# Dealing the dense node groups anew over the stages of a four-layer GNN kernel, and DRAM tables with contiguous rows per partition

**Profiler page.** One profiled execution on the slowest core, in us unless ns is written; L12 is line 12 of the kernel. 1 busy time (PEld: TensorE's weight loads), 2 busy tenths in 40 slices (PEclk: granted clock), 3 DMA queues, 4 the chain that ended last, 5 costly groups with the idle time before them and its releaser, 6 DMA issues. The chain is left out here.

```text
span 4090.0 us, 67788 instructions
## 1 busy us (share of the span) xinstructions
PE 3233.0 (79%) x24692; PEld 2877.2 (70%) x24692; DVE 2791.3 (68%) x3563; ACT 2406.6 (59%) x3788; POOL 2375.0 (58%) x2125
## 2 busy tenths in 40 slices
PE   5968799968999687887869966887978878688552
PEld 5967677747777576776869965776668768577452
DVE  6958688857888566886845557786238867588431
ACT  0038699957888476775746623775548744577210
POOL 5774487736665137752256743774547742676476
PEclk9979899989999898998979988998989989899866
DMA  2353377746665675549858868554955579555541
GB/s 68 93 152 101 130 253 250 244 159 197 216 215 179 200 214 183 192 151 260 231 176 249 251 202 277 181 191 148 278 186 184 176 217 321 177 189 169 170 152 55
DMA packets 676524, 780.76 MB, mean 191 GB/s; under 512 B 73823, under 2 KB 529201, under 8 KB 676280
## 3 DMA queue, kind: packets, MB, share of 16 engines
q1 hardware_dynamic: 595320, 667.11, 50.8%
q0 software_dynamic: 62720, 101.20, 9.7%
q10 hardware_dynamic: 18240, 9.18, 0.7%
HBM read 467.64 MB, written 312.10 MB: 191 GB/s over the span
## 5 line engine op out<-in xcount | busy, mean ns | idle before, releaser
L1290 POOL DMA_INDIRECT ring<-level,idx_lvl x784 | 855.7, 1091 | 472.9 <-issue 329.7
L424 DVE TENSOR_REDUCE small<-buf 128x7 f32<-128x896 f32 x560 | 600.3, 1082 | 368.6 <-ACT buf L357 307.5
L290 PE MATMUL psum<-center,buf 128*128 128x128 f32 x5880 | 754.1, 285 | 92.4 <-ACT buf L352 51.6
L290 PEld LDWEIGHTS psum<-center,buf 128*128 128x128 f32 x5880 | 715.8, 199 | 158.1 <-issue 67.1
L281 PE MATMUL psum<-ident,buf 128*128 128x128 f32 x4312 | 592.0, 284 | 256.8 <-DVE buf L418 94.9
L281 PEld LDWEIGHTS psum<-ident,buf 128*128 128x128 f32 x4312 | 497.4, 146 | 319.0 <-issue 112.1
L385 ACT ACTIVATE buf<-psum,cols 128x896 f32<-128x896 f32 x560 | 593.6, 1097 | 84.3 <-PE psum L281 84.1
L357 ACT ACTIVATE buf<-psum 128x896 f32<-128x896 f32 x420 | 384.1, 918 | 271.4 <-PE psum L290 267.0
L418 DVE TENSOR_TENSOR buf<-psum,small 128x896 f32<-128x896 f32 x448 | 475.3, 1084 | 42.9 <-ACT small L377 40.5
L1912 DVE TENSOR_TENSOR buf<-psum,extra 128x896 f32<-128x896 f32 x168 | 182.5, 1086 | 259.0 <-PE psum L1787 132.7
L445 DVE SCALAR_TENSOR_TENSOR buf<-buf 128x896 f32<-128x896 f32 x252 | 271.8, 1088 | 80.8 <-ACT buf L385 77.6
(11 more groups left out here) (197 smaller groups left out, 6301.4 us busy)
## 6 DMA issues: line engine op xcount, KB each, us to landing
level<-buf SPq DMA_DIRECT2D x280, 448.0 KB, 4.0
extra<-sums SPq DMA_DIRECT2D x168, 448.0 KB, 4.4
buf<-level SPq DMA_DIRECT2D x168, 448.0 KB
sums<-extra SPq DMA_DIRECT2D x140, 448.0 KB, 4.8
buf<-in_x_dram SPq DMA_DIRECT2D x112, 448.0 KB, 4.2
out_dram<-buf SPq DMA_DIRECT2D x112, 448.0 KB, 2.5
extra<-match SPq DMA_DIRECT2D x101, 448.0 KB
ring<-match SPq DMA_DIRECT2D x39, 448.0 KB
```

What stands on the lines that cost most here:

```text
L290: mm = pe.matmul(ps(j)[:, at], B(j, k)[:, at], m, start=not bias, stop=not bias or last_of_bank(t))
L424: step(dve.tensor_reduce(small[:, j, 4 if last else 0, :], wide(B(j, 5 if last and not source else 2)), AX_X, ALU.add))
L1290: pool.indirect_dma_start(out=rows[IN[j]][:, k * P:(k + 1) * P], out_offset=None, in_=table, in_offset=bass.IndirectOffsetOnAxis(ap=idx_lv ...
```

**Starting point.**

- median of 3 runs: 4099.7 us (4094.15 to 4102.9)
- profiled execution: time, span: 4091.69 us, 4090.0 us
- PE, PEld busy: 3233.0 us (79%), 2877.2 us (70%)
- DVE busy: 2791.3 us (68%)
- ACT busy: 2406.6 us (59%)
- POOL busy: 2375.0 us (58%)
- mean granted TensorE clock: 0.924
- DMA: 676524 packets, 780.76 MB, mean 191 GB/s; under 2 KB 529201

**Reference program.**

```python
h = x + segment_sum(norm[:, None] * x[src], dst)          # twice, with layer norm and elu
x = _layernorm(x + elu(layernorm(h) * gamma + beta))
msg = relu(obj[src] + rel + obj[dst])                     # relational layer, over edge_attr
x = _layernorm(x + relu(segment_sum(msg, dst)))
x = _layernorm(x + sage(relu(sage(x))))                   # mean of neighbours, x @ W_self.T + agg @ W_neigh.T + b
x = _layernorm(x + segment_sum(x[src] * norm, dst))       # LightGCN
```

**Modification.** The 112 dense groups are dealt anew. `BESIDE` holds for each level the iterations (of 4 dense groups) and the edge groups per iteration.

| stage | dense groups before | after |
|---|---|---|
| first part | 12 | 8 |
| level 0 | 28 in 7 iterations, 4 edge groups each | 16 in 4, 7 each |
| levels 1, 3, 4, 5, each | 16 in 4 iterations, 7 edge groups each | 20 in 5, 6 each (the last has 4) |
| level 2 | 8 | 8 |

Level 0 takes the plan that the other four had; these get a new one. The `join` add of level 0 moves from GpSimd to VectorE. The edge groups rotate through 4 input and 3 output buffers by their number. The tables in DRAM (`src_x`, `dst_x`, `level1` to `level5`) hold a group as (p k), not (k p), so that a partition's 7 rows are one contiguous 3584 bytes; the indices of the level gathers are recomputed for this by some small VectorE operations, once. The diff, without the text of the plans:

```diff
--- before.py
+++ after.py
@@ -40,7 +40,7 @@
 LO = 256
 NBUF = 6
 JOINED = (0, 1, 5)
-BESIDE = {0: (7, 4), 1: (4, 7), 3: (4, 7), 4: (4, 7), 5: (4, 7)}
+BESIDE = {0: (4, 7), 1: (5, 6), 3: (5, 6), 4: (5, 6), 5: (5, 6)}
 RELATIONAL_DENSE = 8
 DST_INFO = {2: (0, 66), 3: (66, 130), 4: (130, 196)}
 RELATIONAL_PLAN = (
...
@@ -166,12 +166,13 @@
 class Places:
 
 
-    def __init__(self, plan, n, names, once=()):
+    def __init__(self, plan, n, names, once=(), edges=("", 0, 0)):
         self.order = []
         for tick in range(n + 1):
             for _, name, j, late in plan.events:
                 it = tick - late
-                if 0 <= it < n and (name in names or (name in once and it == n - 1)):
+                if 0 <= it < n and (name in names or (name in once and it == n - 1)
+                                    or (name == edges[0] and it * edges[1] + j < edges[2])):
                     self.order.append((name, it, j))
         self.index = {key: i for i, key in enumerate(self.order)}
 
@@ -581,7 +582,7 @@
 
         def edge_rows(ap, g):
 
-            return ap[bass.ds(g * GW, GW), :].rearrange("(k p) d -> p k d", p=P)
+            return ap[bass.ds(g * GW, GW), :].rearrange("(p k) d -> p k d", p=P)
 
 
         with ExitStack() as ctx:
@@ -662,7 +663,7 @@
                 pool.affine_select(out=upper[:, :], in_=ones_sq[:, :], compare_op=ALU.is_gt, fill=0.0, base=0,
                                    pattern=[[1, P]], channel_multiplier=-1).then_inc(pool_done, 1)
                 pool.iota(iota_i[:, :], [[1, HI]], base=0, channel_multiplier=0).then_inc(pool_done, 1)
-                pool.iota(edge_no_i[:, :], [[P, ET]], base=0, channel_multiplier=1).then_inc(pool_done, 1)
+                pool.iota(edge_no_i.rearrange("p (g k) -> p g k", k=G), [[GW, NG], [1, G]], base=0, channel_multiplier=G).then_inc(pool_done, 1)
                 pool.memset(eps_t[:, 0:1], EPS).then_inc(pool_done, 1)
                 pool.memset(eps_t[:, 1:2], EPS * EPS).then_inc(pool_done, 1)
 
@@ -773,7 +774,7 @@
 
 
         DENSE = -(-N // GW)
-        DENSE_IT = 3
+        DENSE_IT = 2
         SRC_IT = EP // ROWS
         assert SRC_IT * ROWS == EP
         assert (DENSE_IT + sum(n for n, _ in BESIDE.values())) * US + RELATIONAL_DENSE == DENSE
@@ -1097,6 +1098,10 @@
             sem = phase_semaphores(nc, ctx, "")
 
             v, a = sem("wt_dve"), sem("wt_act")
+            SEVENTH = 2 ** 16 // G + 1
+            assert all(t * SEVENTH >> 16 == t // G and t * SEVENTH < 2 ** 24 for t in range(ET))
+            at_i = ctx.enter_context(nc.sbuf_tensor("at_i", [P, 3, ET], I32))
+            at_f = ctx.enter_context(nc.sbuf_tensor("at_f", [P, 2, ET], F32))
             block = ctx.enter_context(nc.Block())
             out_src, in_src, first_src = info[:, 0, :, 2], info[:, 0, :, 1], info[:, 0, :, 0]
 
@@ -1109,15 +1114,36 @@
 
                 dve.tensor_scalar(tmp[:, 2, :], in_src, 0.5, None, ALU.is_gt).then_inc(v, 1)
                 dve.tensor_scalar(edge_no[:, :], edge_no[:, :], float(EP), None, ALU.add).then_inc(v, 1)
-                dve.wait_ge(v, 5)
+                dve.tensor_copy(at_i[:, 0, :], first_src).then_inc(v, 1)
+                dve.wait_ge(v, 6)
                 dve.tensor_tensor(starts[:, :], starts[:, :], dstP[:, :], ALU.add).then_inc(v, 1)
+
+                dve.tensor_scalar(at_i[:, 1, :], at_i[:, 0, :], P - 1, None, ALU.bitwise_and).then_inc(v, 1)
+                dve.tensor_scalar(at_i[:, 2, :], at_i[:, 0, :], P.bit_length() - 1, None, ALU.logical_shift_right
+                                  ).then_inc(v, 1)
+                dve.wait_ge(v, 9)
+                dve.tensor_copy(idx_out[:, :], starts[:, :]).then_inc(v, 1)
+                dve.tensor_copy(at_f[:, :, :], at_i[:, 1:3, :]).then_inc(v, 1)
+                dve.wait_ge(v, 11)
+                dve.scalar_tensor_tensor(out=first_src, in0=at_f[:, 0, :], scalar=float(G), in1=at_f[:, 1, :],
+                                         op0=ALU.mult, op1=ALU.add).then_inc(v, 1)
+                dve.tensor_scalar(at_f[:, 1, :], at_f[:, 1, :], float(SEVENTH), None, ALU.mult).then_inc(v, 1)
+                dve.wait_ge(v, 13)
+                dve.tensor_copy(at_i[:, 0, :], at_f[:, 1, :]).then_inc(v, 1)
+                dve.wait_ge(v, 14)
+                dve.tensor_scalar(at_i[:, 0, :], at_i[:, 0, :], 16, None, ALU.logical_shift_right).then_inc(v, 1)
+                dve.wait_ge(v, 15)
+                dve.tensor_copy(at_f[:, 0, :], at_i[:, 0, :]).then_inc(v, 1)
+                dve.wait_ge(v, 16)
+                dve.scalar_tensor_tensor(out=first_src, in0=at_f[:, 0, :], scalar=float(GW - G), in1=first_src,
+                                         op0=ALU.mult, op1=ALU.add).then_inc(v, 1)
+                dve.wait_ge(v, 17)
                 dve.tensor_tensor(first_src, first_src, edge_no[:, :], ALU.subtract).then_inc(v, 1)
-                dve.wait_ge(v, 7)
-                dve.tensor_copy(idx_out[:, :], starts[:, :]).then_inc(v, 1)
+                dve.wait_ge(v, 18)
                 dve.tensor_tensor(first_src, first_src, tmp[:, 2, :], ALU.mult).then_inc(v, 1)
-                dve.wait_ge(v, 9)
+                dve.wait_ge(v, 19)
                 dve.tensor_tensor(first_src, first_src, edge_no[:, :], ALU.add).then_inc(v, 1)
-                dve.wait_ge(v, 10)
+                dve.wait_ge(v, 20)
                 dve.tensor_copy(idx_lvl[:, :], first_src).then_inc(v, 1)
                 dve.wait_ge(a, 2)
                 dve.tensor_tensor(w_gcn[:, :], tmp[:, 0, :], wP[:, :], ALU.mult).then_inc(v, 1)
@@ -1172,34 +1198,22 @@
     match_dram, sums_dram, node_rows, NG = (env[k] for k in ("match_dram", "sums_dram", "node_rows", "NG"))
     edge_rows = env["edge_rows"]
     N_IT, EDGES = BESIDE[level]
-    assert NG == N_IT * EDGES
+    assert (N_IT - 1) * EDGES < NG <= N_IT * EDGES
     edge_stages = dict.fromkeys(("gask", "weigh", "gsum", "gcopy", "ends"), EDGES)
-    edge_stages.update(dict.fromkeys(("carry1", "carry2", "carry3", "carry4", "carry5"), 1))
-    PLAN = Plan(BESIDE_PLANS[EDGES], others=edge_stages)
+    carries = dict.fromkeys(("carry1", "carry2", "carry3", "carry4", "carry5"), 1)
+    PLAN = Plan(BESIDE_PLANS[min(level, 1)], others={**edge_stages, **carries})
     ahead = [n for l, (n, _) in BESIDE.items() if l < level]
     base = (env["DENSE_IT"] + sum(ahead)) * US + (RELATIONAL_DENSE if level > 2 else 0)
-    if EDGES == 7:
-        IN, IN_BACK, IN_USES = [0, 1, 2, 0, 1, 2, 3], [4, 4, 4, 3, 3, 3, 7], [2, 2, 2, 1]
-        OUT, OUT_BACK, OUT_USES = [0, 1, 0, 1, 0, 1, 2], [3, 3, 2, 2, 2, 2, 7], [3, 3, 1]
-    else:
-        IN, IN_BACK, IN_USES = [0, 1, 2, 3], [4] * 4, [1] * 4
-        OUT, OUT_BACK, OUT_USES = [0, 1, 0, 1], [2] * 4, [2, 2, 0]
-
-    def in_use(it, p):
-
-        return it * IN_USES[IN[p]] + IN[:p + 1].count(IN[p])
-
-    def out_use(it, p):
-        return it * OUT_USES[OUT[p]] + OUT[:p + 1].count(OUT[p])
+    IN, OUT = 4, 3
 
     def wide(ap):
         return ap.rearrange("p (k d) -> p k d", d=P)
 
-    places = Places(PLAN, N_IT, (*Chain.LAST_READ, "gsum"), once=("carry1",))
+    places = Places(PLAN, N_IT, Chain.LAST_READ, once=("carry1",), edges=("gsum", EDGES, NG))
 
     with ExitStack() as ctx:
         sem = phase_semaphores(nc, ctx, f"_{level}")
-        chain = Chain(env, sem, "b", PLAN, N_IT, dve_joins=level > 0, places=places,
+        chain = Chain(env, sem, "b", PLAN, N_IT, dve_joins=True, places=places,
                       others=lambda pe, *key: wait_others(pe, *key))
         carry = Carry(nc, env, sem, ctx, level, places.at("carry1", N_IT - 1, 0))
         gathered, match_in = ([sem(f"{n}{b}") for b in range(4)] for n in ("gathered", "b_match_in"))
@@ -1239,18 +1253,20 @@
 
             def body(stage, it, j):
                 n = EDGES * it + j
+                if stage in edge_stages and n >= NG:
+                    return
                 if stage == "gask":
-                    wait(sp, summed, n + (1 - IN_BACK[j]))
-                    sp.dma_start(match[IN[j]], match_dram[bass.ds(n, 1)].rearrange("a p w -> (a p) w")
-                                 ).then_inc(match_in[IN[j]], 16)
+                    wait(sp, summed, n + 1 - IN)
+                    sp.dma_start(match[n % IN], match_dram[bass.ds(n, 1)].rearrange("a p w -> (a p) w")
+                                 ).then_inc(match_in[n % IN], 16)
                     if level == 0:
-                        sp.dma_start(wide(rows[IN[j]]), edge_rows(table, n)).then_inc(gathered[IN[j]], 16)
-                        if not (first(it) and j < 2):
+                        sp.dma_start(wide(rows[n % IN]), edge_rows(table, n)).then_inc(gathered[n % IN], 16)
+                        if n >= 2:
                             keep(n - 2)
                 elif stage == "ends":
                     sp.wait_ge(copied, n + 1)
-                    sp.dma_start(sums_dram[bass.ds(n, 1)].rearrange("a p w -> (a p) w"), sums[OUT[j]]
```

(39 more changed lines are left out.)

**Outcome.** The edit saved 0.94% of the run time.

The changed kernel takes 4062.77 us (median of 4 runs, 4054.86 to 4064.49) against 4100.97 us: the ratio is 0.9906, with a 95% interval of 0.9888 to 0.9924. It is faster by 38 us, or 0.9%; forecast were 100 us, and 4062.8 us lies outside the range of 3945 to 4048 us.

The account below looks back on a forecast made before the run. It took the gather to bound level 1 and the dense groups level 0; -142 (level 0) - 52 (first part) + 112 (gather levels) + 2 (indices) - 20 (tables) = -100 gave 4000 us; predicted 3998, range 3945 to 4048.

Parts of the forecast that it names:

- The four gather levels: Levels 1, 3, 4 and 5: four more dense groups each make a level about 332 us, +28 us each, +112 in all.
- Level 0: With 16 dense groups it becomes a stage like level 1, 450 - 304 us less, minus a few for table traffic: -142 us.
- The first part: Loses one iteration of four dense groups at about 14 us each: -52 us, if the source chain starts that much earlier.
- the index arithmetic: Recomputing the level gathers' indices for the new table layout adds 2 us.
- The flat tables: Same bytes in a seventh of the packets: at most 19 us in level 4's update, -20 us for all updates.
- The strongest other way: Gather levels pay 16 us a dense group (+256), first part saves nothing: 4214 us; chance of any slower result 0.05.

**Why the prediction was close in four terms and wrong in one.**

The main cause of the outcome: a dense group costs about the same wherever it stands, so moving 16 of them from the front into the gather levels gives back nearly all that it takes. The first part and level 0 lost 16 groups and 201.5 us (46.7 + 154.8), 12.6 us a group. Levels 1, 3, 4 and 5 gained 16 groups and 185.3 us, 11.6 us a group. The difference, 16 us, and 20 us that the updates got shorter with the flat tables are the 37 us of the two spans; the medians differ by 38 us.

**The four gather levels, forecast +28 us each, measured +43 to +48.5.** This is the step that failed. It held that the gather, 272 us of the 304 us that it looked at, carried the level, so that four more groups would find room beside it, and it sized the level after as VectorE's work, 276 us, over a share of 87%, plus some 15 us for filling and draining. The work was nearly right: VectorE was busy 282 us in the 366 us of level 1. The idle time was not. The first add of a dense group comes 62 us into the level, the update starts 17 us after the last add, and VectorE stands idle for 57 us of the 126 us at the two ends of the level, not 15. Its busy share of the whole level was 77% (282 / 366), and 74% before (234 / 317): never 87%. The length that the new one was compared with was read short too, 304 us where the level took 317.3; by this luck the miss was 20 us and not 34.

**How much room the gather left** was measured by leaving three of seven gathers out of the old kernel's four levels: they got 11 us shorter each, and the dense groups of level 1 came every 15.2 us in place of 15.85. The prediction's own sizing, 226 us of VectorE over 87% plus 15 us, gives a level of 275 us without the gather, 29 us under the 304 that it took for its length and 42 us under the true 317; without the gather's hold level 1 took 307.0 us. So the gather held the old levels, but only by 0.6 to 1.0 us a group, and the room that the prediction counted on, 29 us a level, was 11. What four more groups cost once that room is used up it had nearly right: 57 us, where level 1 went from 307.0 to 365.8. With the same gathers left out of the changed kernel, its four levels got 2 us shorter each. The sum by intervals is then plain. In level 1, four more intervals of 15.07 us cost 60.3 us, and the 15 that were there shrink from 15.85 to 15.07 us, -11.7: together 48.6 us, measured 48.5.

**Level 0, forecast -142, measured -154.8.** The reading that it would become a stage like level 1 was right: it took 318.0 us, and level 1 of the kernel before 317.3. Both lengths had been read short, 450 us for 472.8 and 304 for 318.0, and the two errors cancelled in part.

**The first part, forecast -52 with +2 for the index arithmetic, measured -46.7.** The dense groups of the removed iteration came every 13.3 us, so four are 53 us; the prediction said about 14 us each, which would be 56, and booked 52. The first add of the source chain came 50.4 us earlier (443.1 us for 493.5). With the flat tables alone the first part grew by 3.9 us, twice what was forecast for the index arithmetic.

**The flat tables, forecast -20, measured -20.** With them alone the kernel took 4074.8 us against 4095.0. Nearly all of it lies in the updates of levels 4 (14.5 us) and 2 (6.7 us), whose DMA engines were full (shares of 1.10 and 1.03); in level 4's update the rate rose from 315 to 364 GB/s with the engines still full. The updates of levels 0 and 1, with a DMA share of 0.91 in their steady part, gained nothing: no engine waited for a DMA there.

**The strongest other way**, that a group in the gather levels costs 16 us and the first part saves nothing, was too dear in its first half: an added interval is 15 us, but with the gather's slack taken off a group cost 11.6 us, 185 us in all and not 256. It failed in the first part too, which did save its time.

**What sets the 15 us** is only partly settled. It is not the gather (above). It is no single engine's share of the edge work: with 20 us a level taken off VectorE, TensorE or ScalarE alone, the four levels got shorter by 14, 20 and 12 us in all, 3 to 5 us each, and dense groups still came every 14.9 to 15.1 us, and with all three taken off by 40 us, to one dense group every 14.67 us. It is not the wait of a group's first step for the add of the group before in its slot: with that wait moved to two steps later the adds stayed 15.07 us apart and the kernel at 4058.5 us, and the time went over to the wait for the next copy. So an iteration didn't advance as fast as its busiest engine allows. Nor is it the dense groups' own work: in the first part of the kernel before, with no edge groups beside them, they came every 13.3 us, and with all three engines' edge work cut a level's interval holds the same 12 us or so of each engine and takes 1.4 us more. What remains is the arrangement of the levels: the fixed orders of their plan, the edge steps between the dense ones, and the turns of the four PSUM places, which the first part doesn't have. Which of them holds the pace wasn't tried.

**What to carry to other kernels.**

Filler is only free in the slack of what it stands beside, and that slack is measured by taking the supposed bottleneck away, not by the difference of two busy times: here 11 us a level, where a sizing by VectorE's busy time suggested 29 to 42. Size a stage as filling + (n - 1) intervals + draining, each read from the lines of one recurring instruction, and never by a busy share from the middle of another stage. When moving work from one place to another, price a unit at both ends first; if the prices are near each other (12.6 and 11.6 us here), the move is worth their difference times the units and no more.

**What the runs showed of the hardware.**

With the DMA engines full, the update of level 4 ran at 315 to 318 GB/s with about three quarters of its bytes in packets of 512 bytes, and at 364 to 376 GB/s with these in packets of 3584 bytes. Three engines at 92%, 89% and 85% looked like a throughput limit, yet a tenth less work for TensorE left the interval within 1% (15.07 to 14.92 us): a high share in the steady part didn't mean that the engine set the pace. With about 12 us of work an interval for each of the three, dense groups came every 13.3 us in one arrangement and every 14.67 us in another.
